# A sixth PSUM bank for the scan's input, an earlier skip product, and a new order of the scan units

## The chip, the cores and the metric

The kernel runs on all 8 cores of one Trainium2 chip, each core on its own four images with all the weights; the cores do not talk to each other. The metric is the device time of the slowest core in microseconds (us).

## What is computed

A small vision tower: patch embedding, then four Mamba layers (state size 16, inner width 384, 16 tokens per image, 64 tokens per core), then a mixture of eight experts, with norms between. The part that matters here is inside a Mamba layer:

```python
dt = softplus(einsum('btr,dr->btd', dt, dtw) + dtb)
A = -exp(A_log)
dA = exp(einsum('btd,dn->btdn', dt, A))
dBu = (dt * xc)[..., None] * Bs[:, :, None, :]
def step(h, inp):
    dA_t, dBu_t, C_t = inp
    h = dA_t * h + dBu_t
    y = einsum('bdn,bn->bd', h, C_t)
    return (h, y)
y = ys + xc * Dp          # the skip term
y = y * silu(z)
```

## The kernel before

The 384 inner channels lie as three groups of 128 partitions; 64 tokens times 3 groups make 192 columns. The 16 states are dealt out as eight **units** of two states, so a unit is 128 x 384. Each layer runs, for every unit, five kinds of steps, and four tuples at the head of the file write out by hand in which order each engine takes them:

- D (ScalarE, `decay`): dA of a unit. For units 0, 4 and 7 straight from dt by six small activations; for the others one activation of the product that GpSimd made before (A, `times_A`).
- the scan's input u*B: for units 0 and 1 a product on VectorE (B, `times_B`) from B rows that TensorE has broadcast into a PSUM bank (`B_rows`); for the other six an outer product on TensorE, a pair of units at a time (P, `outer_pair`; pair 0 is units 2 and 3, pair 1 units 4 and 5, pair 2 units 6 and 7). The outer products need u transposed, which ScalarE copies out of PSUM (V, `u_copy`).
- S (VectorE, `scan`): one scan instruction of 384 columns; unit 7, the last, in two halves.
- C: the product with C, on VectorE for units 5, 6 and 7 (`times_C`, straight from the C rows in PSUM), on GpSimd for units 0 to 4, from copies that ScalarE makes in three pieces (K, `C_copy`).
- Y (TensorE, `y_sum`): four matmul instructions that add a unit's product into the sum over the states in psY. The sum begins with the skip term (`y_skip`), a product of xc and D.

When all units are in, VectorE gates the sum (`gate_y`), TensorE projects it, and the norm and the next layer follow.

The scan's inputs lie in a ring of PSUM banks. There are five, psX2, psZ, the second bank of psB, psO and the first bank of psC, taken in turn by the position of the unit in the scan order. The first bank of psC also holds C rows, so whoever writes there waits for the C copies; a bank used a second time waits for the scan that read it the first time. The first bank of psB holds the B rows and is not in the ring.

Before the scans, TensorE adds |x| and the logarithm in `softplus_sum`, then issues `B_rows`, `u_transposes`, `C_rows`, `y_skip` and one matmul of zeros (`add_zeros`), in this order, and then PE_ORDER. Semaphores order everything between engines and also within VectorE. Matmuls in fp32 appear in the trace as two instructions each.

Of the kernel before, what the change touches and what calls it, by code (L numbers as in the profile page):

```python
# [17 lines left out]
D = 192  # L18
# [5 lines left out]
B = 32  # L24
BC = B // CORES
NTOK = BC * T
C = DI // 128
# [15 lines left out]
CT = C * NTOK  # L43
# [4 lines left out]
NU = (2,) * 8  # L48
UNITS = len(NU)
U0 = tuple(sum(NU[:i]) for i in range(UNITS))  # L50
DTA_ACT = (0, 4, 7)
PE_PAIRS = ((2, 3), (4, 5), (6, 7))
CB_GROUPS = ((0, 1), (2, 3), (4,))
ACT_ORDER = (("D", 0), ("V", 0), ("D", 1), ("D", 3), ("K", 0), ("K", 1), ("D", 2), ("D", 5), ("K", 2), ("D", 4),
             ("D", 6), ("D", 7))
DVE_ORDER = (("B", 0), ("B", 1), ("S", 0), ("S", 1), ("S", 3), ("S", 2), ("S", 5), ("C", 5), ("S", 4), ("S", 6),
             ("C", 6), ("S", 7), ("C", 7))
POOL_ORDER = (("A", 1), ("A", 3), ("A", 2), ("A", 5), ("C", 0), ("C", 1), ("A", 6), ("C", 3), ("C", 2), ("C", 4))
PE_ORDER = (("P", 0), ("P", 1), ("P", 2), ("Y", 0), ("Y", 1), ("Y", 5), ("Y", 3), ("Y", 2), ("Y", 6), ("Y", 4),
            ("Y", 7))  # L60


def units_of(order, step):
    return [i for s, i in order if s == step]


DTA_POOL = units_of(POOL_ORDER, "A")
B_ORDER, SCAN_ORDER = units_of(DVE_ORDER, "B"), units_of(DVE_ORDER, "S")
P_ORDER, Y_ORDER = units_of(PE_ORDER, "P"), units_of(PE_ORDER, "Y")
NB_DVE = sum(NU[i] for i in B_ORDER)  # L70
NB_PE = (NST - NB_DVE) // 2
HC_DVE, HC_POOL = units_of(DVE_ORDER, "C"), units_of(POOL_ORDER, "C")
DECAY_ORDER, CB_ORDER = units_of(ACT_ORDER, "D"), units_of(ACT_ORDER, "K")
NPOOL = sum(NU[i] for i in HC_POOL)


# [2 lines left out]
CONV_ORDER = ((0, 0), (1, 0), (2, 0), (1, 1), (3, 0), (2, 1), (1, 2), (3, 1), (2, 2), (3, 2))  # L79

SPLIT = SCAN_ORDER[-1]
SCANS = UNITS + NU[SPLIT] - 1
YC_DVE = len(HC_DVE) + NU[SPLIT] - 1
CONV_DVE = units_of(CONV_ORDER, 0)
# [3 lines left out]
BUSY = dict(tok=12, tok_T=1, in_first=2, x_proj=0, abs=2, softplus=0, uT=1, norm=3, in_proj=0, hT=13, logits=2)  # L88
# [5 lines left out]
def tower_program(nc, patches, tok_w, tok_b, in_w, xp_w, dt_w, out_w, lngb, gtok, smalls, a_log,  # L94
# [9 lines left out]
    with ctx:  # L104
# [68 lines left out]
        uT = sb("uT", [128, C, 128])  # L173
        hs = sb("hs", [128, NST * CT])
        Cb = sb("Cb", [128, NPOOL, NTOK])
        yg = sb("yg", [128, C, NTOK])
# [44 lines left out]
        psC = pb("psC", [128, 2, 512])  # L221

        psX2, psZ = pb("psX2", [128, 512]), pb("psZ", [128, 512])

        psB = pb("psB", [128, 2, 512])

        psY, psO = pb("psY", [128, 512]), pb("psO", [128, 512])
# [6 lines left out]
        y_in = psY[:, 0:CT].rearrange("p (c n) -> p c n", c=C)  # L234
        bT_out = psO[0:NTOK, 0:2 * NB_PE]
        uT_out = psO[:, 0:C * 128].rearrange("p (c n) -> p c n", c=C)
        ring = (psX2, psZ, psB[:, 1, :], psO, psC[:, 0, :])
        RING = len(ring)
        B_all, C_all = psB.rearrange("p b n -> p (b n)"), psC.rearrange("p b n -> p (b n)")
        NB = 512 // NTOK  # L240

# [11 lines left out]
            return buf[:, U0[i] * CT:(U0[i] + NU[i]) * CT]  # L253

        def dBu(i):
            return ring[SCAN_ORDER.index(i) % RING][:, 0:NU[i] * CT]

        def by_state(ap, i):
            return ap.rearrange("p (n c t) -> p c n t" if i == SPLIT else "p (c n t) -> p c n t", c=C, n=NU[i])

# [21 lines left out]
        B_mm, C_mm, Cb_done = sem("B_mm"), sem("C_mm"), sem("Cb_done")  # L282
# [3 lines left out]
        uB_done, scan_done = sem("uB_done"), sem("scan_done")  # L286
# [25 lines left out]
        with nc.Block() as block:  # L312
# [49 lines left out]
            def _(pe):  # L362
# [63 lines left out]
                def softplus_sum(l):  # L426

                    pe.wait_ge(xabs_done, l + 1)
                    pe.matmul(dt_in, ident[:, :], xabs[:, :, :], start=False, stop=False, skip_group_check=True)
                    keep_busy(BUSY["softplus"])  # L430
                    pe.wait_ge(lnw_done, l + 1)
                    pe.matmul(dt_in, ident[:, :], lnw[:, :, :], start=False, stop=True,  # L432
                              skip_group_check=True).then_inc(sum_mm, 1)
# [12 lines left out]
                def outer_pair(l, j):  # L446

                    pe.wait_ge(uT_done, l + 1)
                    pe.wait_ge(Bd_done, l + 1)
                    q = max(SCAN_ORDER.index(i) for i in PE_PAIRS[j])  # L450
                    if q >= RING - 1:

                        pe.wait_ge(Cb_done, len(CB_GROUPS) * l + 2)
                    if q >= RING:
                        pe.wait_ge(scan_done, SCANS * l + q - RING + 1)
                    for c in range(C):
                        for h, i in enumerate(PE_PAIRS[j]):
                            rows = slice(h * NTOK, (h + 1) * NTOK)
                            mm = pe.matmul(by_state(dBu(i), i)[:, c, :, :], uT[rows, c, :], Bd[rows, 2 * j:2 * j + 2, :],  # L459
                                           start=True, stop=True, skip_group_check=True)  # L460
                    mm.then_inc(dBu_mm, 1)
# [8 lines left out]
                def B_rows(l):  # L470
                    pe.wait_ge(bc_lo, l + 1)
                    if l == 0:
                        pe.wait_ge(sel_done, 1)
                    broadcasts(B_all, 0, NB_DVE, B_mm)
# [4 lines left out]
                def y_skip(l):  # L479

                    pe.wait_ge(xd_done, l + 1)
                    pe.matmul(psY[:, 0:CT], ident[:, :], xd[:, :, :].rearrange("p c n -> p (c n)"),
                              start=True, stop=False, skip_group_check=True)

                def y_sum(l, i):
# [4 lines left out]
                    for n in range(NU[i]):  # L490
                        if i == SPLIT and n > 0:
                            pe.wait_ge(hC_dve, YC_DVE * l + HC_DVE.index(i) + 1 + n)
# [53 lines left out]
                def add_zeros(n):  # L546

                    for i in range(n):
                        pe.matmul(psY[:, CT:512], zeros[:, :], zeros[:, 0:1].to_broadcast([128, 512 - CT]), start=False,
                                  stop=False, skip_group_check=True)  # L550
# [5 lines left out]
                for l in range(LAYERS):  # L556
                    pe.wait_ge(ld_in[l], 16)
                    in_proj_conv(l)
                    in_proj_gate(l)
                    if l == 0:  # L560
                        pe.wait_ge(ld_xp, 32)
                    else:
                        pe.wait_ge(ld_lay[l], LDLAY)
                    keep_busy(BUSY["x_proj"])
                    x_proj(l)
                    if l < LAYERS - 1:
                        gain_rows(l)
                    if l == LAYERS - 1:
                        keep_busy(BUSY["abs"])
                    softplus_sum(l)  # L570
                    B_rows(l)
                    u_transposes(l)
                    C_rows(l)
                    y_skip(l)
                    add_zeros(BUSY["uT"])
                    for step, i in PE_ORDER:
                        dict(P=outer_pair, Y=y_sum)[step](l, i)
                    out_proj(l)
                    if l == LAYERS - 1:
                        residual_transposes()  # L580
                    if l < LAYERS - 1:
                        residual_in(l)
                        keep_busy(BUSY["norm"])
                        norm_out(l)
                        keep_busy(BUSY["in_proj"])
# [88 lines left out]
            def _(act):  # L674
# [102 lines left out]
                for l in range(LAYERS):  # L777
# [6 lines left out]
                    if l < LAYERS - 1:  # L784
                        gain_copy(l)
                    for step, i in ACT_ORDER:
                        dict(D=decay, K=C_copy, V=u_copy)[step](l, i)
# [43 lines left out]
            def _(dve):  # L831
# [42 lines left out]

                def times_B(l, i):
                    n0, n = U0[i], NU[i]
                    q = SCAN_ORDER.index(i)
                    dve.wait_ge(B_mm, l + 1)
                    dve.wait_ge(z_done, l + 1)
                    if q >= RING:  # L880
                        dve.wait_ge(scan_done, SCANS * l + q - RING + 1)
                    dve.tensor_tensor(by_state(dBu(i), i), u[:, :, :].unsqueeze(2).to_broadcast([128, C, n, NTOK]),
                                      B_all[:, state_cols(n0, n)].rearrange("p (n t) -> p n t", n=n).unsqueeze(1)
                                      .to_broadcast([128, C, n, NTOK]), ALU.mult).then_inc(uB_done, 1)
# [92 lines left out]
                for l in range(LAYERS):  # L977
# [8 lines left out]
                    dve.wait_ge(u_done, l + 1)  # L986
                    for step, i in DVE_ORDER:
                        dict(B=times_B, S=scan, C=times_C)[step](l, i)
# [105 lines left out]
            def _(pool):  # L1094
# [73 lines left out]
                for l in range(LAYERS):  # L1168
# [3 lines left out]
                    split_parts(l)  # L1172
                    for step, i in POOL_ORDER:
                        dict(A=times_A, C=times_C)[step](l, i)
# [65 lines left out]
```

## Time and profile before

| | |
|---|---|
| three runs | 131.04, 131.10, 131.28 us, median 131.1 |
| profiled execution | 131.74 us, span of its slowest core (core 5) 130.0 us |
| spans of the other cores | 128.2 to 129.3 us, granted clock 0.996 to 1.000 |
| busy, share of the span | TensorE 89%, VectorE 64%, ScalarE 52%, GpSimd 42% |
| chain that ended last | TensorE 54%, VectorE 18%, issue 11%, ScalarE 8%, DMA 5% |

The span runs from the first to the last instruction of a core; the execution's time is longer by what lies around it. A layer takes about 22.5 us, and the stretch from its first scan to the last y sum about 9.8 us of it. Durations in a timeline run from an instruction's start to its end; two instructions of one engine can overlap, so the step from start to start is shorter than the duration.

### The profile page before, as it was taken

The page shows a single profiled execution, that of the slowest core. Times are in us where ns is not written, and L with a number is a line of the kernel's source. Part 1 is how long each engine was busy: PE and PEld are TensorE (multiplying, and loading weights), DVE is VectorE, ACT ScalarE, POOL GpSimd, SP SyncE. Part 2 cuts the span into 40 slices and gives each one's busy share as a digit, 9 for nine tenths or more (in the row PEclk, how much of TensorE's full clock was granted, in tenths as well). Part 3 has the DMA queues.
Part 4 walks back from the last instruction along what each step waited for, and adds up shares of the span by engine and source line. Part 5 has one row for each costly group of instructions (what it writes and reads, how often), then busy time and mean ns, then how long its engine had stood idle before and what let it go on. Part 6 is the DMA issues. An engine that isn't in the chain of part 4 may idle for free.

```text
span 130.0 us, 2645 instructions; the slowest of 8 cores (128.2 to 130.0 us)
## 1 busy us (share of the span) xinstructions
PE 116.0 (89%) x918; PEld 83.4 (64%) x918; DVE 82.9 (64%) x219; ACT 67.0 (52%) x194; POOL 54.4 (42%) x85
## 2 busy tenths in 40 slices
PE   7989989988898999889899988979998999999970
PEld 2248857975785788588579848747984434647840
DVE  6606479985546999354799936479973569825121
ACT  3004789800776981277698137769802265508101
POOL 4001489934128994413899342489930000000000
PEclk9999999999999999999999999999999999999999
DMA  2975999100029399999999999995000000000000
GB/s 57 249 165 111 234 243 223 51 3 0 3 39 270 60 228 212 241 275 275 253 271 268 249 242 255 239 227 167 4 0 0 5 0 0 0 5 0 0 0 15
DMA packets 8068, 16.70 MB, mean 129 GB/s; under 512 B 1948, under 2 KB 4440, under 8 KB 8056
## 3 DMA queue, kind: packets, MB, share of 16 engines
q1 hardware_dynamic: 7256, 16.22, 51.5%
q10 hardware_dynamic: 800, 0.32, 1.4%
q8 instruction: 7, 0.11, 0.4%
q14 instruction: 5, 0.04, 0.1%
HBM read 16.49 MB, written 0.05 MB: 127 GB/s over the span
## 4 chain that ended last, share of the span: by engine, by line
PE 54%; DVE 18%; issue 11%; ACT 8%; DMA 5%; DVEq 0%; SPq 0%; ACTq 0%
DVE hs L894 12%; PE psY L494 7%; PE psY L636 6%; DMA tokw_sb<-in_tok_w_dram 5%; ACT dA L713 5%; PE psZ L380 4%; PE psO L506 4%; PE psC L380 3%; PE psY L544 3%; PE psX L416 3%; PE psC L616 2%; PE psB L616 2%; DVE hs L915 2%; PE psX L432 2%; PE psB L403 2%
## 5 line engine op out<-in xcount | busy, mean ns | idle before, releaser
L494 PE MATMUL psY<-hs,ident 128*128 128x192 f32 x128 | 23.5, 336 | 1.0 <-DVE hs L915 1.0
L494 PEld LDWEIGHTS psY<-hs,ident 128*128 128x128 f32 x128 | 20.4, 189 | 3.5 <-DVE hs L915 2.2
L713 ACT ACTIVATE dA<-dt,na_sb 128x60 f32<-128x60 f32 x72 | 18.2, 334 | 3.3 <-DVE dt L873 3.3
L1133 POOL TENSOR_TENSOR hs<-hs,Cb 128x384 f32<-128x384 f32 x20 | 19.4, 994 | 0.0
L1124 POOL TENSOR_TENSOR dtA<-dt,na_sb 128x384 f32<-128x384 f32 x20 | 16.6, 851 | 0.7 <-POOL BCs L1107 0.7
L544 PE MATMUL psY<-zeros 128*128 128x512 bf16 x41 | 12.9, 454 | 1.0 <-DVE zeros L955 1.0
L719 ACT ACTIVATE dA<-dtA 128x360 f32<-128x360 f32 x20 | 9.1, 496 | 2.3 <-POOL dtA L1124 2.3
L743 ACT ACTIVATE squares<-psO 64x192 f32<-64x192 f32 x3 | 1.0, 324 | 14.9 <-PE psO L506 14.9
L636 PE MATMUL psY<-wo_sb,hs 128*64 128x192 f32 x96 | 8.5, 329 | 0.0
L544 PEld LDWEIGHTS psY<-zeros 128*128 128x128 bf16 x41 | 4.3, 114 | 5.8 <-issue 3.0
L894 DVE TENSOR_TENSOR_SCAN hs<-dA,psX 128x384 f32<-128x384 f32 x8 | 7.6, 950 | 0.5
L459 PE MATMUL psB<-Bd,uT 64*128 64x128 f32 x48 | 7.5, 289 | 0.0
L636 PEld LDWEIGHTS psY<-wo_sb,hs 128*64 128x64 f32 x96 | 6.6, 137 | 1.3 <-issue 0.5
L894 DVE TENSOR_TENSOR_SCAN hs<-dA,psZ 128x384 f32<-128x384 f32 x8 | 7.4, 927 | 0.0
L804 ACT ACTIVATE dA<-hb 128x384 f32<-128x384 f32 x8 | 4.1, 520 | 6.4 <-DVE hb L1023 6.2
L1158 POOL TENSOR_TENSOR xd<-xc,sm_sb 128x192 f32<-128x192 f32 x4 | 2.0, 510 | 10.7 <-ACT xc L686 10.7
L506 PE MATMUL psO<-outw_sb,yg 128*64 128x192 f32 x24 | 4.6, 330 | 1.6 <-DVE yg L923 1.6
L380 PE MATMUL psZ<-xT,inw_sb 96*128 96x128 f32 x48 | 6.0, 275 | 0.0
L459 PEld LDWEIGHTS psB<-Bd,uT 64*128 64x128 f32 x48 | 5.9, 187 | 0.0
L380 PEld LDWEIGHTS psZ<-xT,inw_sb 96*128 96x128 f32 x48 | 5.7, 192 | 0.0
L850 DVE SCALAR_TENSOR_TENSOR acc<-psC,sm_sb,acc 128x60 f32<-128x60 f32 (+2 forms) x24 | 5.5, 270 | 0.3
L915 DVE TENSOR_TENSOR hs<-hs,psC 128x384 f32<-128x384 f32 x8 | 4.4, 555 | 1.5 <-DVE hs L894 0.5
(187 smaller groups left out, 245.5 us busy)
## 6 DMA issues: line engine op xcount, KB each, us to landing
wo_sb<-in_wo_dram SPq DMA_DIRECT2D x8, 576.0 KB, 16.8
wia_sb<-in_wi_dram SPq DMA_DIRECT2D x8, 288.0 KB, 14.2
inw_sb<-in_in_w_dram SPq DMA_DIRECT2D x3, 576.0 KB, 7.9
bi_sb<-in_bi_dram SPq DMA_DIRECT2D x2, 768.0 KB
wib_sb<-in_wi_dram SPq DMA_DIRECT2D x16, 96.0 KB, 14.9
outw_sb<-in_out_w_dram SPq DMA_DIRECT2D x4, 288.0 KB, 5.8
xpw_sb<-in_xp_w_dram SPq DMA_DIRECT2D x4, 192.0 KB
wia_sb<-in_wi_dram SPq DMA_DIRECT2D x8, 96.0 KB, 14.3
```

Source lines behind the costliest of these rows:

```text
L380: return pe.matmul(dst, inw_sb[:, l % 2, k, e * 128:(e + 1) * 128], xT[:, l, k, :], start=(k == 0), stop=(k == 1))
L459: mm = pe.matmul(by_state(dBu(i), i)[:, c, :, :], uT[rows, c, :], Bd[rows, 2 * j:2 * j + 2, :], start=True, stop=True, skip_group_check=True)
L494: mm = pe.matmul(y_in, ident[:, :], by_state(unit(hs, i), i)[:, :, n, :], start=False, stop=last, skip_group_check=True)
L506: mm = pe.matmul(psO[0:NTOK, 0:D], yg[:, c, :], outw_sb[:, l, c, :], start=(c == 0), stop=(c == C - 1))
L544: pe.matmul(bank[:, :], zeros[:, :], zeros[:, 0:1].to_broadcast([128, 512]), start=True, stop=True)
L636: mm = pe.matmul(down[o * NTOK:(o + 1) * NTOK, :], hgT[:, p % 2, f, o * NTOK:(o + 1) * NTOK], wo_sb[:, 2 * p + o, f, :], start=(p == 0 and ...
L713: a = act.activation(seqs(by_state(unit(dA, i), i)[:, c, n, :])[:, :, 1:T], seqs(dt[:, c, :])[:, :, 1:T], ACT.Exp, scale=na_sb[:, l, c, U0 ...
L719: act.activation(seqs(unit(dA, i))[:, :, 1:T], seqs(unit(dtA, i))[:, :, 1:T], ACT.Exp).then_inc(dA_done, 1)
L894: dve.tensor_tensor_scan(unit(hs, i), unit(dA, i), dBu(i), 0.0, ALU.mult, ALU.add).then_inc(scan_done, 1)
L915: dve.tensor_tensor(by_state(unit(hs, i), i), by_state(unit(hs, i), i), C_all[:, state_cols(n0, n)].rearrange("p (n t) -> p n t", n=n).uns ...
L1124: pool.tensor_tensor(by_state(unit(dtA, i), i), dt[:, :, :].unsqueeze(2).to_broadcast([128, C, n, NTOK]), na_sb[:, l, :, n0:n0 + n].unsque ...
L1133: pool.tensor_tensor(by_state(unit(hs, i), i), by_state(unit(hs, i), i), Cb[:, U0[i]:U0[i] + n, :].unsqueeze(1).to_broadcast([128, C, n, N ...
```

## The change

- The ring gets a sixth bank, the one of the B rows. Which bank a unit takes is now a table (`SLOTS`). The outer product that writes the bank of the B rows waits for both u*B products of the layer; the waits for the C copies and for a reused bank are worked out for each unit of a pair instead of for its later one.
- Units are scanned in the order 0 1 3 5 2 4 6 7 (before: 0 1 3 2 5 4 6 7). The C product of unit 5 stays at the eighth place on VectorE and so comes behind the scan of unit 2.
- ScalarE, GpSimd and TensorE take their steps in other orders.
- `y_skip` moves to just behind `softplus_sum`; the matmul of zeros is dropped.

```diff
-ACT_ORDER = (("D", 0), ("V", 0), ("D", 1), ("D", 3), ("K", 0), ("K", 1), ("D", 2), ("D", 5), ("K", 2), ("D", 4),
+ACT_ORDER = (("D", 0), ("V", 0), ("D", 1), ("K", 0), ("D", 3), ("K", 1), ("D", 5), ("D", 2), ("K", 2), ("D", 4),
              ("D", 6), ("D", 7))
-DVE_ORDER = (("B", 0), ("B", 1), ("S", 0), ("S", 1), ("S", 3), ("S", 2), ("S", 5), ("C", 5), ("S", 4), ("S", 6),
+DVE_ORDER = (("B", 0), ("B", 1), ("S", 0), ("S", 1), ("S", 3), ("S", 5), ("S", 2), ("C", 5), ("S", 4), ("S", 6),
              ("C", 6), ("S", 7), ("C", 7))
-POOL_ORDER = (("A", 1), ("A", 3), ("A", 2), ("A", 5), ("C", 0), ("C", 1), ("A", 6), ("C", 3), ("C", 2), ("C", 4))
-PE_ORDER = (("P", 0), ("P", 1), ("P", 2), ("Y", 0), ("Y", 1), ("Y", 5), ("Y", 3), ("Y", 2), ("Y", 6), ("Y", 4),
+POOL_ORDER = (("A", 1), ("A", 3), ("A", 5), ("A", 2), ("C", 1), ("C", 3), ("A", 6), ("C", 2), ("C", 0), ("C", 4))
+PE_ORDER = (("P", 0), ("P", 1), ("P", 2), ("Y", 1), ("Y", 3), ("Y", 5), ("Y", 2), ("Y", 0), ("Y", 6), ("Y", 4),
             ("Y", 7))
...
+CB_BANK0 = max(CB_ORDER.index(g) for g, us in enumerate(CB_GROUPS) if U0[us[0]] < 512 // NTOK) + 1
...
+SLOTS = (0, 1, 2, 3, 4, 0, 5, 1)
+SLOT_B, SLOT_C = 4, 5
...
-        ring = (psX2, psZ, psB[:, 1, :], psO, psC[:, 0, :])
-        RING = len(ring)
+        ring = (psX2, psZ, psB[:, 1, :], psO, psB[:, 0, :], psC[:, 0, :])
...
-            return ring[SCAN_ORDER.index(i) % RING][:, 0:NU[i] * CT]
+            return ring[SLOTS[SCAN_ORDER.index(i)]][:, 0:NU[i] * CT]
...
-                    q = max(SCAN_ORDER.index(i) for i in PE_PAIRS[j])
-                    if q >= RING - 1:
-
-                        pe.wait_ge(Cb_done, len(CB_GROUPS) * l + 2)
-                    if q >= RING:
-                        pe.wait_ge(scan_done, SCANS * l + q - RING + 1)
+                    for q in [SCAN_ORDER.index(i) for i in PE_PAIRS[j]]:
+                        if SLOTS[q] == SLOT_B:
+                            pe.wait_ge(uB_done, len(B_ORDER) * (l + 1))
+                        if SLOTS[q] == SLOT_C:
+                            pe.wait_ge(Cb_done, len(CB_GROUPS) * l + CB_BANK0)
+                        if SLOTS[q] in SLOTS[:q]:
+                            pe.wait_ge(scan_done, SCANS * l + SLOTS.index(SLOTS[q]) + 1)
...
                     softplus_sum(l)
+                    y_skip(l)
                     B_rows(l)
                     u_transposes(l)
                     C_rows(l)
-                    y_skip(l)
-                    add_zeros(BUSY["uT"])
...
-                    q = SCAN_ORDER.index(i)
...
-                    if q >= RING:
-                        dve.wait_ge(scan_done, SCANS * l + q - RING + 1)
```

## Rows read from the trace of the kernel before

**Rows 1.** The chain of waits, third layer: start us, us, engine, tile, line
```profile
72.94 2.23 PE psY L494 x12
```

**Rows 2.** VectorE's timeline, third layer: start us, us, engine, line, operation, count
```profile
65.33 0.95 DVE L894 TENSOR_TENSOR_SCAN hs<-dA,psX 128x384 f32<-128x384 f32 x1
66.20 0.93 DVE L894 TENSOR_TENSOR_SCAN hs<-dA,psZ 128x384 f32<-128x384 f32 x1
67.16 0.95 DVE L894 TENSOR_TENSOR_SCAN hs<-dA,psB 128x384 f32<-128x384 f32 x1
68.03 0.93 DVE L894 TENSOR_TENSOR_SCAN hs<-dA,psO 128x384 f32<-128x384 f32 x1
68.87 0.93 DVE L894 TENSOR_TENSOR_SCAN hs<-dA,psC 128x384 f32<-128x384 f32 x1
69.93 0.55 DVE L915 TENSOR_TENSOR hs<-hs,psC 128x384 f32<-128x384 f32 x1
...
71.27 0.93 DVE L894 TENSOR_TENSOR_SCAN hs<-dA,psZ 128x384 f32<-128x384 f32 x1
72.33 0.55 DVE L915 TENSOR_TENSOR hs<-hs,psC 128x384 f32<-128x384 f32 x1
...
73.26 0.53 DVE L899 TENSOR_TENSOR_SCAN hs<-dA,psB 128x192 f32<-128x192 f32 x1
73.71 0.59 DVE L911 TENSOR_TENSOR hs<-hs,psC 128x192 f32<-128x192 f32 x2
```

**Rows 3.** The scans of line 894, unit 3's group: count, ns min/median/max, first and last start
```profile
L894 DVE TENSOR_TENSOR_SCAN hs<-dA,psB x4: 954/954/955, 21.5 to 89.7; 128x384 f32<-128x384 f32 x4
```

**Rows 4.** TensorE's timeline, third layer
```profile
62.68 0.59 PE L432 MATMUL psX<-lnw,ident 128*128 128x192 f32 x2
...
63.75 0.29 PE L465 MATMUL psB<-BCs,selb 128*128 128x64 bf16 x4 [0.48 <-POOL BCs L1107]
...
65.47 0.57 PE L482 MATMUL psY<-xd,ident 128*128 128x192 f32 x2
...
66.10 0.37 PE L459 MATMUL psO<-Bd,uT 64*128 64x128 f32 x1
...
66.77 0.27 PE L459 MATMUL psB<-Bd,uT 64*128 64x128 f32 x1
...
67.25 0.37 PE L459 MATMUL psC<-Bd,uT 64*128 64x128 f32 x1
```

**Rows 5.** ScalarE's timeline, third layer
```profile
65.20 0.47 ACT L724 ACTIVATE uT<-psO 128x384 f32<-128x384 f32 x1
65.57 0.88 ACT L719 ACTIVATE dA<-dtA 128x360 f32<-128x360 f32 x2
66.36 0.63 ACT L729 ACTIVATE Cb<-psC 128x256 f32<-128x256 f32 x2
66.89 0.89 ACT L719 ACTIVATE dA<-dtA 128x360 f32<-128x360 f32 x2
...
69.92 0.50 ACT L719 ACTIVATE dA<-dtA 128x360 f32<-128x360 f32 x1 [0.58 <-POOL dtA L1124]
```

**Rows 6.** GpSimd's timeline, third layer
```profile
63.87 3.32 POOL L1124 TENSOR_TENSOR dtA<-dt,na_sb 128x384 f32<-128x384 f32 x4 [0.17 <-POOL BCs L1107]
...
64.78 1.62 POOL L1124 TENSOR_TENSOR dtA<-dt,na_sb 128x384 f32<-128x384 f32 x2
...
67.15 1.95 POOL L1133 TENSOR_TENSOR hs<-hs,Cb 128x384 f32<-128x384 f32 x2
...
69.85 2.92 POOL L1133 TENSOR_TENSOR hs<-hs,Cb 128x384 f32<-128x384 f32 x3
```

**Rows 7.** Stretch: us, busy PE, PEld, DVE, ACT, POOL, clock, DMA share, GB/s
```profile
65.70:74.90 9.20, 8.76 (x71) 7.50 (x70) 8.90 (x14) 5.56 (x20) 7.07 (x8) 1.00 1.04 259
```

**Rows 8.** TensorE's timeline: filler matmuls of line 544 at the start and in the last layer
```profile
0.97 5.30 PE L544 MATMUL psY<-zeros 128*128 128x512 bf16 x12 [0.97 <-DVE zeros L955]
...
99.38 2.99 PE L544 MATMUL psY<-zeros 128*128 128x512 bf16 x13
```

## The prediction, made before the changed kernel was timed
> **What bounds the kernel now.** I read the views from the coarse one to the fine ones. First the chain of waits, to see which engine ends a layer: it runs through the scans on VectorE, then through twelve matmul instructions of the y sums, 2.23 us, behind which the gating stands [rows 1]. The part that the change touches is thus on the chain twice, as VectorE's scans and as TensorE's tail behind them; what is hidden beside them earns nothing. Then VectorE's timeline in the third layer [rows 2]. The reader is to look at starts, not durations. A scan lasts 0.93 to 0.95 us, but the next one starts 0.87 us (65.33 to 66.20) or 0.84 us (68.03 to 68.87) after it, because the tail of one overlaps the head of the next. Two places break that rhythm. Unit 3's scan starts 0.96 us behind unit 1's. The C product of unit 5 starts 1.06 us behind the scan of unit 5, and that of unit 6 1.06 us behind unit 6's: each needs the whole result of the instruction just ahead of it. The third view is the four scans of unit 3 over the whole run: all last 954 ns, the last at 89.7 us [rows 3], where the scan in the same rhythm lasts 0.93 [rows 2]; so the break is in all four layers and I multiply by four. Then TensorE, ScalarE and GpSimd around these points [rows 4, 5, 6], to see what each break waits for and what would be late next.
>
> Unit 3's scan needs its outer product. Pair (2, 3) starts at 66.10 and its last matmul runs from 66.77 to 67.04; the scan starts at 67.16 [rows 2, 4]. That is the wait. The decay of unit 3 was done by 66.45, the two of 65.57 taken together [rows 5].
>
> **Part 1: the skip product.** It issues two matmul instructions, 0.57 us together [rows 4], from between the C rows and the outer products to the place behind the logarithm's sum. The zero-adding matmul behind it goes. At the new place TensorE is idle: the sum starts at 62.68 and lasts 0.59, the B rows wait for GpSimd until 63.75 [rows 4]. The pair takes about 2 x 0.17 us of issue, from some 63.0 to 63.4, and its last result falls near 63.7. Cost 0; without that cover it would be at most 0.34 us. What was removed lets pair (2, 3) start when the copy of u is there: 65.20 + 0.47 = 65.67 [rows 5]. From a release to the matmul I take 0.05 to 0.23 us (0.23 is what lies between the end of the C copies, 66.36 + 0.63 = 66.99, and the next pair's records near 67.21 to 67.25 [rows 4, 5]), so the pair starts at 65.72 to 65.90 and ends, 0.94 later as now, by 66.66 to 66.84. It also gets a new wait, for both u*B products on VectorE, since unit 2 now writes the bank of the B rows. They stand ahead of unit 0's scan, which starts at 65.33, and overlap it by 0.08 at most [rows 2], so they are done by 65.41 and that wait is over before the other. If it were not, the pair, both later pairs and all y sums would queue behind it.
>
> **Part 2: the rhythm of the scans.** Unit 3's scan is now limited only by unit 1's: 66.20 + 0.845 = 67.05 instead of 67.16, and it runs without a restart. The order becomes 0, 1, 3, 5, 2, then the C product of unit 5, now with unit 2's scan between it and its operand. From unit 1's scan to that product there are four steps. Today they are 0.96 + 0.87 + 0.84 + 1.06 = 3.73 us [rows 2]. The new ones are four independent steps. A scan followed by an independent product is in the trace too, with half the length: the second half scan of unit 7, 0.53 us long, has the next product 0.45 us behind it (73.26 to 73.71) [rows 2], the same 0.08 of overlap as between scans. So 4 x 0.845 = 3.38, a gain of 0.35 us. Its bounds: if the product had to wait for the scan's end, as behind a stall, 1.06 stays and the gain is 0.14; nothing supports more than 0.36. I take 0.35. Behind it nothing changes order on VectorE: unit 6's product starts 2.40 us later (69.93 to 72.33), still directly behind its scan, so at 71.98.
>
> The rule that speaks against this: the Trainium skill, VectorE: DVE Perf Modes, section "The DRAIN you can't avoid", says that each operation's pipeline flush keeps the next from starting until the pipe is empty, and that a semaphore costs nothing extra. Read so, moving the product away from its operand is worth nothing. The trace disagrees: 0.84 between starts against a length of 0.93, and 1.06 only where the operand is awaited [rows 2]. I keep it as a rival.
>
> **Part 3: what must keep up.** Pair (4, 5) must now serve unit 5's scan at 67.89, one step earlier than today. It loses its wait for the C copies and waits only for unit 0's scan (ended 66.28 [rows 2]), so it follows pair (2, 3) directly: start 66.5 to 66.9, end 67.5 to 67.85. In time, with little to spare at the late bound. ScalarE: the first C copy moves ahead of unit 3's decay. The two copies take 0.53 us of issue (66.36 to 66.89), so one delays that decay by 0.27, to end near 66.72, before 67.05 [rows 5]. Unit 5's decay takes unit 2's old place, 66.89 to 67.4, before 67.89. It needs the third GpSimd product, which ends near 63.87 + 3.32 x 3/4 = 66.36, with its overlap 66.4 [rows 6]. Unit 6's decay at 69.92 to 70.42 waits for GpSimd [rows 5]; unit 6's scan will want it at 71.27 - 0.35 = 70.92.
>
> GpSimd does the same ten products. The first C product there is now unit 1's, wanted at 67.15 [rows 6], while unit 1's scan ends at 66.20 + 0.93 = 67.13 [rows 2]; the signal makes it start about 0.06 late, and a restart perhaps 0.12 more: behind its own wait the first of the four products has the next 0.91 behind it (63.87 to 64.78), the others take (67.15 - 64.78) / 3 = 0.79 [rows 6]. Today the last three C products run from 69.85 and take 2.92, so the last but one ends near 71.8 [rows 6]. In the new order that is unit 0's: 71.8 to 72.0. The last, unit 4's, ends near 72.8 to 72.95; its y sum comes second in the tail.
>
> TensorE's tail: unit 6's y sum starts 0.06 after unit 6's product has ended, 72.94 behind 72.33 + 0.55 [rows 1, 2], so it could start at 72.59. Unit 0's y sum stands in front: from 71.86, four instructions at (2.23 - 0.33) / 11 = 0.17 us [rows 1], to about 72.6. Level, so I take 0.01 off: 0.34 per layer. The tail of twelve is unchanged, unit 4's sum wants its product at 73.3, unit 7's parts come 0.35 earlier with the rest.
>
> The removed stall goes over into the next layer as it is: gating, projection and norm hang on the tail [rows 1]. Sum: 4 x 0.34 = 1.36 us. The profiled execution took 131.74 us with a span of 130.0, which would become 128.6; that execution lies 0.64 above the median of the runs shown, 131.1, from which I subtract: 131.1 - 1.36 = 129.74, and I say 129.8.
>
> **The rivals.**
> (a) GpSimd late: with both delays, 0.18 us, unit 0's y sum holds TensorE until 72.7 or 72.8 and costs about 0.10 per layer. Gain 4 x 0.24 = 0.96: 130.1 to 130.2. For it: GpSimd is busy from 63.87 to 69.10 and from 69.85 to 72.77 [rows 6], with unit 6's product between, so nothing absorbs a delay. Against it: back-to-back sums need no restart.
> (b) The pipe empties behind each scan whoever follows, the skill's rule. As a mechanism of this kernel: the product of unit 5 keeps its 1.06 and only unit 3's wait goes, 4 x 0.11 to 0.14 = 0.44 to 0.56: 130.6 to 130.7. The rows speak against it.
> (c) The gain is turned into a new wait at unit 5's scan. Today pair (4, 5) starts at 67.25 [rows 4], only 0.12 behind the end of unit 1's scan and 0.26 behind the C copies; if something tied to unit 1's scan, and not the copies, released it, it ends near 68.2 again, unit 5's scan slips from 67.89 to 68.25, and the layer gains 0.35 - 0.36: no change, 131.1. Against it: the only scan it waits for ended at 66.28.
> (d) The one that ends slower: TensorE's clock. The stretch of the scans is granted 1.00 with TensorE busy 8.76 of 9.20 us [rows 7]. The change takes a matmul out and spreads the sums: each of the five y sums before the tail now waits for its own product, with idle stretches of 0.1 to 0.4 us by the ends worked out above. If the clock fell to the lower level, 1.2 GHz, in one layer's tail, its matmuls take twice as long: the twelve fillers at the start of the run take 5.30 / 12 = 0.44 us each, the thirteen later ones 2.99 / 13 = 0.23 [rows 8], about the ratio of its two levels, 1.2 and 2.4 GHz. The tail's 2.23 us grows by up to 2.2: 129.74 + 2.2 = 131.9. It decides as soon as more than 1.36 / 2.2, some six tenths, of one tail run slow. Against it: idle time in this stretch grows only from 0.44 to about 1 us of 9.
>
> **How the numbers follow.** Forecast 0.61, (a) 0.12, (b) 0.06, (c) 0.08, (d) 0.06, and 0.07 for mixtures, mostly small gains. What a measurement of this kernel can tell from no change is about 0.2%, 0.26 us. Faster: 0.61 + 0.12 + 0.06 + 0.06 = 0.85; same: (c) and a little of the mixtures, 0.09; slower: (d), 0.06. The forecast's own range is 129.5 to 130.1 (gains of 0.25 to 0.40 per layer). The whole range leaves out (c) and (d), 0.14, and reaches to (b): up to 130.7; below, to 129.3, for a rhythm slightly better and the spread of the runs.
>
> **What would show it.** In the changed kernel's third layer: unit 3's scan 0.85 behind unit 1's and 0.93 long; unit 5's product 0.85 behind unit 2's scan; 3.38 from unit 1's scan to that product; the tail's start 0.06 behind unit 6's product and 6.4 us behind unit 1's scan, where it is 6.74 now; pair (4, 5) ended before unit 5's scan; granted clock 1.00. The prediction is wrong if a scan waits for a pair or a decay, if TensorE is still in unit 0's y sum when unit 6's product ends, or if the product behind unit 2's scan starts over 0.95 us after it.

## The result, and the profile of the changed kernel

The changed kernel took 129.74 us in the median of four runs (129.52 to 129.96), the kernel before 131.11 (131.04 to 131.28). The ratio is 0.9887, 95% interval 0.9867 to 0.9907: 1.37 us off 131.11, clearly more than the 0.2% that can be told from no change. The profiled execution took 129.81 us, its slowest core's span is 128.0.

VectorE's timeline of the changed kernel in the third layer answers to [rows 2]. The scans in order are those of units 0, 1, 3, 5 and 2, then unit 5's product; further down unit 6's scan and product. The last row is the gating.

```profile
64.12 0.95 DVE L893 TENSOR_TENSOR_SCAN hs<-dA,psX 128x384 f32<-128x384 f32 x1
64.99 0.93 DVE L893 TENSOR_TENSOR_SCAN hs<-dA,psZ 128x384 f32<-128x384 f32 x1
65.84 0.93 DVE L893 TENSOR_TENSOR_SCAN hs<-dA,psB 128x384 f32<-128x384 f32 x1
66.68 0.93 DVE L893 TENSOR_TENSOR_SCAN hs<-dA,psO 128x384 f32<-128x384 f32 x1
67.53 0.93 DVE L893 TENSOR_TENSOR_SCAN hs<-dA,psB 128x384 f32<-128x384 f32 x1
68.37 0.53 DVE L914 TENSOR_TENSOR hs<-hs,psC 128x384 f32<-128x384 f32 x1
...
69.68 0.93 DVE L893 TENSOR_TENSOR_SCAN hs<-dA,psC 128x384 f32<-128x384 f32 x1
70.74 0.56 DVE L914 TENSOR_TENSOR hs<-hs,psC 128x384 f32<-128x384 f32 x1
...
73.62 0.48 DVE L922 TENSOR_TENSOR yg<-psY,sz 128x64 f32<-128x64 f32 x3 [0.25 <-PE psY L497]
```

The reader is to see that the four steps from unit 1's scan to unit 5's product are now 0.85, 0.84, 0.85 and 0.84, together 3.38 us where they were 3.73 [rows 2]. Unit 6's product, which still stands directly behind its scan, is still 1.06 behind it. The scans of line 893 over the whole run say the same of all layers: those that read the psB banks (units 3 and 2) last 927 ns in the median, where unit 3's lasted 954 [rows 3].

```profile
L893 DVE TENSOR_TENSOR_SCAN hs<-dA,psB x8: 926/927/929, 20.9 to 89.7; 128x384 f32<-128x384 f32 x8
```

TensorE's timeline of the changed kernel, against [rows 4]: the sum, the skip product, the B rows, pair (2, 3), and the first matmuls of pairs (4, 5) and (6, 7).

```profile
61.48 0.59 PE L434 MATMUL psX<-lnw,ident 128*128 128x192 f32 x2
61.91 0.49 PE L485 MATMUL psY<-xd,ident 128*128 128x192 f32 x2
62.55 0.29 PE L468 MATMUL psB<-BCs,selb 128*128 128x64 bf16 x4 [0.16 <-POOL BCs L1106]
...
64.52 0.94 PE L462 MATMUL psB<-Bd,uT 64*128 64x128 f32 x12
65.29 0.28 PE L462 MATMUL psX<-Bd,uT 64*128 64x128 f32 x1
...
66.07 0.34 PE L462 MATMUL psC<-Bd,uT 64*128 64x128 f32 x1
```

The skip product fills idle time: the B rows still start with their release from GpSimd, and what was 0.48 us of idle ahead of them [rows 4] is 0.16. Pair (2, 3) starts 0.40 us behind unit 0's scan instead of 0.77.

ScalarE and GpSimd of the changed kernel, against [rows 5] and [rows 6]: the copy of u, the first C copy, unit 3's decay, unit 6's decay; the four A products, the first two C products, the last three.

```profile
64.00 0.47 ACT L726 ACTIVATE uT<-psO 128x384 f32<-128x384 f32 x1
...
64.76 0.36 ACT L731 ACTIVATE Cb<-psC 128x256 f32<-128x256 f32 x1
65.03 0.49 ACT L721 ACTIVATE dA<-dtA 128x360 f32<-128x360 f32 x1
...
68.78 0.50 ACT L721 ACTIVATE dA<-dtA 128x360 f32<-128x360 f32 x1 [0.64 <-POOL dtA L1123]
```
```profile
62.67 3.32 POOL L1123 TENSOR_TENSOR dtA<-dt,na_sb 128x384 f32<-128x384 f32 x4 [0.17 <-POOL BCs L1106]
66.00 1.96 POOL L1132 TENSOR_TENSOR hs<-hs,Cb 128x384 f32<-128x384 f32 x2
...
68.70 2.92 POOL L1132 TENSOR_TENSOR hs<-hs,Cb 128x384 f32<-128x384 f32 x3
```

Last the chain of waits of the changed kernel and its busy times, against [rows 1] and [rows 7].

```profile
70.72 2.88 PE psY L497 x16
...
73.62 0.36 DVE yg L922 x2
```
```profile
64.50:73.30 8.80, 8.63 (x68) 7.28 (x68) 8.67 (x14) 5.56 (x20) 7.11 (x8) 1.00 1.04 274
```

The chain now goes through 16 y-sum instructions instead of 12: unit 0's four stand ahead of the tail with no gap. They start at 70.72, just behind GpSimd's product of unit 0, the second of its last three, which ends near 70.65 by the row above. Before them the chain runs over earlier y sums back to GpSimd's products, no longer over the scans. From the first scan to the gating the third layer took 75.19 - 65.33 = 9.86 us before and takes 73.62 - 64.12 = 9.50: 0.36 per layer, 1.44 in four. All eight cores show it in every layer: 9.86 to 9.88 us before and 9.49 to 9.51 after in the second to the fourth, 10.28 to 10.30 and 9.90 to 9.91 in the first.

### The profile page after: what moved, and what is told of

The parts are those of the page before. It is cut to its first block, busy times and chain, and to the rows that moved or that the text cites. A ratio compares the mean times of both kernels' runs of the same rounds, so it can differ in the third digit from the quotient of the medians.

```text
span 128.0 us, 2633 instructions; the slowest of 8 cores (126.4 to 128.0 us)
## 1 busy us (share of the span) xinstructions
PE 116.9 (91%) x914; PEld 83.1 (65%) x914; DVE 82.0 (64%) x219; ACT 67.0 (52%) x194; POOL 54.6 (43%) x85
## 4 chain that ended last, share of the span: by engine, by line
PE 66%; issue 8%; DVE 8%; POOL 7%; ACT 5%; DMA 4%; DVEq 0%; POOLq 0%; ACTq 0%
PE psY L497 17%; PE psY L638 6%; POOL dtA L1123 5%; DMA tokw_sb<-in_tok_w_dram 4%; PE psZ L382 4%; PE psO L509 4%; PE psC L382 3%; PE psY L547 3%; DVE hs L893 3%; PE psX L418 3%; POOL hs L1132 2%; PE psB L618 2%; PE psC L618 2%; PE psO L372 2%; PE psX L434 2%
## 5 line engine op out<-in xcount | busy, mean ns | idle before, releaser
L497 PE MATMUL psY<-hs,ident 128*128 128x192 f32 x128 | 26.0, 343 | 0.8
L893 DVE TENSOR_TENSOR_SCAN hs<-dA,psB 128x384 f32<-128x384 f32 x8 | 7.4, 928 | 0.0
L382 PE MATMUL psC<-xT,inw_sb 96*128 96x128 f32 x32 | 4.5, 284 | 0.7 <-DVE xT L952 0.7
L509 PEld LDWEIGHTS psO<-outw_sb,yg 128*64 128x64 f32 x24 | 3.0, 136 | 3.1 <-issue 2.7
```

Source lines behind the costliest of these rows:

```text
L382: return pe.matmul(dst, inw_sb[:, l % 2, k, e * 128:(e + 1) * 128], xT[:, l, k, :], start=(k == 0), stop=(k == 1))
L497: mm = pe.matmul(y_in, ident[:, :], by_state(unit(hs, i), i)[:, :, n, :], start=False, stop=last, skip_group_check=True)
L509: mm = pe.matmul(psO[0:NTOK, 0:D], yg[:, c, :], outw_sb[:, l, c, :], start=(c == 0), stop=(c == C - 1))
L893: dve.tensor_tensor_scan(unit(hs, i), unit(dA, i), dBu(i), 0.0, ALU.mult, ALU.add).then_inc(scan_done, 1)
```

## The experiments

All ratios are to runs of the kernel before on the same chip (131.6 to 131.7 us there); "layer" is the time from the third layer's first scan to its gating in the profile. The changed kernel was run again beside some of them:

> The changed kernel itself, unedited, beside the others on the same chip, to compare with the experiments: ratio to the kernel before 0.987 to 0.991 as measured first.

| run | ratio (95% interval) | layer, us |
|---|---|---|
| kernel before | 1 | 9.86 |
| changed kernel, again | 0.9884 (0.9849 to 0.9920) | 9.50 |
| skip product moved, zeros dropped, alone | 0.9966 (0.9948 to 0.9984) | 9.73 |
| zeros dropped, alone | 0.9948 (0.9928 to 0.9968) | 9.74 |
| changed kernel, skip product and zeros back | 0.9939 (0.9920 to 0.9958) | 9.62 |
| changed, unit 5's product behind its own scan | 1.0023 (0.9999 to 1.0046) | 10.02 |
| the same, GpSimd's units 0 and 2 swapped | 0.9955 (0.9932 to 0.9977) | 9.73 |
| changed, five banks | 1.0364 (1.0327 to 1.0401) | 10.64 |
| changed, five banks, TensorE filled | 1.0245 (1.0206 to 1.0284) | 10.64 |
| sixth bank alone | 1.0002 (0.9980 to 1.0024) | 9.87 |
| changed, GpSimd's and TensorE's orders of before | 0.9870 (0.9837 to 0.9902) | 9.48 |
| changed, unit 6's decay on ScalarE | 0.9830 (0.9798 to 0.9861), again 0.9835 (0.9806 to 0.9864) | 9.34 |

**The skip product and the zeros.** Three runs: both moves alone on the kernel before, the zeros alone, and both undone in the changed kernel. The diff is that of the first; the second has only its last line, the third is its reverse.

```diff
                     softplus_sum(l)
+                    y_skip(l)
                     B_rows(l)
...
-                    y_skip(l)
-                    add_zeros(BUSY["uT"])
```

> Kernel before, with only the skip product moved behind the logarithm's sum and the matmul of zeros dropped; banks and orders as before. My theory: pair (2, 3) starts 0.3 to 0.4 us earlier, unit 3's scan starts 0.845 us behind unit 1's instead of 0.96 and lasts 0.93, so a layer gains 0.11 + 0.03 = 0.14 us and the run 0.55: 130.55 us. The product of unit 5 stays 1.06 behind its scan. Rival, that the pair was not what the scan waited for: 131.1, no change.

> Kernel before, with only the matmul of zeros dropped; the skip product stays between the C rows and the outer products. My theory: pair (2, 3) starts 0.10 to 0.15 us earlier, which already takes it out of unit 3's way (it is only 0.11 late), so the gain is nearly that of moving both: 0.4 to 0.55 us, 130.55 to 130.7. If a pair cannot start sooner behind the skip product, whatever stands between, 131.1 and the skip product's place is what counts.

> Changed kernel with the skip product and the matmul of zeros back at their old places; six banks and new orders stay. Theory A, VectorE still sets the end of a layer: unit 3's scan is 0.11 to 0.14 us late again and everything behind it, so 4 x 0.14 = 0.55 is lost: 130.3 us. Theory B, what the changed kernel's trace suggests: TensorE is in unit 0's y sum until about 0.1 us after unit 6's product, so most of the delay is hidden there and at most 0.05 per layer is lost: 129.75 to 129.95.

Measured: gains of 0.45 us and 0.68 us, and a ratio 0.0052 above the changed kernel's, a loss of about 0.7 us. Expected were 0.55, 0.4 to 0.55 and, by the first theory, 0.55; distances of 0.2 us are within the intervals. TensorE of the run with both moves has pair (2, 3) here, with unit 0's scan at 65.16; that with the zeros alone has it here, with unit 0's scan at 65.28:

```profile
65.56 0.37 PE L459 MATMUL psO<-Bd,uT 64*128 64x128 f32 x1
```
```profile
65.93 0.37 PE L459 MATMUL psO<-Bd,uT 64*128 64x128 f32 x1
```

So the pair starts 0.40 and 0.65 us behind that scan, against 0.77 before, and both are early enough: unit 3's scan is 0.84 or 0.85 behind unit 1's in both. The step needed was 0.11 us, and the dropped matmul of zeros alone gives 0.12. With both back in the changed kernel the wait is there again, VectorE's timeline:

```profile
65.67 0.93 DVE L894 TENSOR_TENSOR_SCAN hs<-dA,psZ 128x384 f32<-128x384 f32 x1
66.63 0.95 DVE L894 TENSOR_TENSOR_SCAN hs<-dA,psB 128x384 f32<-128x384 f32 x1
```

and it costs the full 0.12 per layer. My second theory there, that TensorE's work on unit 0's sum would hide most of a delay on VectorE, fell: what is hidden is paid back, because unit 6's y sum now waits for its product and its first instruction takes longer, about 0.1 us. The chain shows the block of 16 at 2.98 us instead of 2.88:

```profile
71.42 2.98 PE psY L497 x16
```

**The product behind its own scan.**

```diff
-DVE_ORDER = (("B", 0), ("B", 1), ("S", 0), ("S", 1), ("S", 3), ("S", 5), ("S", 2), ("C", 5), ("S", 4), ("S", 6),
+DVE_ORDER = (("B", 0), ("B", 1), ("S", 0), ("S", 1), ("S", 3), ("S", 5), ("C", 5), ("S", 2), ("S", 4), ("S", 6),
              ("C", 6), ("S", 7), ("C", 7))
```

> Changed kernel with the C product of unit 5 put back directly behind unit 5's own scan, ahead of unit 2's; all else stays. My theory: the product starts 1.06 us behind the scan, VectorE is 0.21 us later from there on, of which TensorE's unit 0 sum hides about 0.1 while the tail then pays a restart of 0.1: 0.2 per layer, 130.5 us. Rival, each operation waits for an empty pipe whoever it is: the order does not matter, 129.75 us and the product 0.93 or more behind whichever scan it follows.

Measured 1.0023, no faster than the kernel before and 1.8 us slower than the changed one, where 0.75 was forecast. VectorE's step is as forecast, unit 5's scan at 67.94 and its product 1.07 behind it; but then GpSimd stands for 0.49 us:

```profile
67.94 0.93 DVE L893 TENSOR_TENSOR_SCAN hs<-dA,psO 128x384 f32<-128x384 f32 x1
69.01 0.56 DVE L914 TENSOR_TENSOR hs<-hs,psC 128x384 f32<-128x384 f32 x1
69.48 0.95 DVE L893 TENSOR_TENSOR_SCAN hs<-dA,psB 128x384 f32<-128x384 f32 x1
```
```profile
70.50 2.91 POOL L1132 TENSOR_TENSOR hs<-hs,Cb 128x384 f32<-128x384 f32 x3 [0.49 <-DVE hs L893]
```

Unit 2's scan is 0.7 us later, GpSimd's next product waits for it, and the last y sums wait for GpSimd. I had counted VectorE's 0.21 alone. To part the two I swapped units 0 and 2 on GpSimd and in the y sums:

> The run with unit 5's product directly behind its scan again, but with units 0 and 2 swapped in GpSimd's C products and in TensorE's y sums, so that GpSimd does not wait for unit 2's scan. In the first form of this experiment GpSimd waited 0.49 us for that scan and a layer became 0.5 us longer. Theory: the 1.06 step remains and costs VectorE 0.21 us; with GpSimd on time a layer is 0.1 to 0.2 us longer than in the changed kernel, so the ratio to the kernel before is 0.993 to 0.996. Rival, that the step on VectorE alone cost the whole 0.45 per layer: ratio about 1.002 again.

Measured 0.9955, within the forecast. GpSimd's last three products start with no gap and the layer is 9.73, that is 0.23 longer than in the changed kernel. Unit 6's product on VectorE comes 0.24 us later (71.34 - 64.48 = 6.86 behind the first scan, 6.62 in the changed kernel); TensorE's sum ahead of unit 6's hides 0.12 of it, and the restart of unit 6's sum adds 0.10. The rest of the first form's loss was the wait on GpSimd. The rival of the emptied pipe is out: the product starts 0.84 behind the scan ahead of it when that is another unit's, and 1.06 when it is the one that it needs.

The two parts of the change add up to its 0.36 us per layer. Unit 3's wait is 0.13 (9.86 to 9.73, in the run with both moves alone). The place of unit 5's product is 0.23 (9.73 in this run, which has the rest of the change apart from the swapped units, to 9.50).

**The sixth bank.** Alone on the kernel before, and taken out of the changed one. The diff is that of the second:

```diff
-SLOTS = (0, 1, 2, 3, 4, 0, 5, 1)
-SLOT_B, SLOT_C = 4, 5
+SLOTS = (0, 1, 2, 3, 4, 0, 1, 2)
+SLOT_B, SLOT_C = 5, 4
...
-        ring = (psX2, psZ, psB[:, 1, :], psO, psB[:, 0, :], psC[:, 0, :])
+        ring = (psX2, psZ, psB[:, 1, :], psO, psC[:, 0, :])
```

> Kernel before with only the sixth bank and the waits worked out per unit; old orders, skip product and zeros at their old places. My theory: pair (4, 5) no longer waits for the C copies and starts earlier, but its units are scanned 0.8 us or more after it has ended already, so nothing moves: 131.1 us. Rival, that the later pairs hold anything up today: faster by up to 0.3.

> Changed kernel with the old ring of five banks, so that unit 2 writes the first bank of psC and pair (2, 3) waits for the C copies instead of the u*B products; new orders and the moved skip product stay. My theory: the pair starts about 0.2 us after the second C copy, which ends 0.8 us behind unit 1's scan's start, and ends 0.94 later, so unit 3's scan starts about 1.95 behind unit 1's instead of 0.85; 1.1 us per layer late, 0.1 of it hidden: 129.75 + 4.0 = about 133.8 us. Rival, that the sixth bank carries nothing and the order alone does it: 129.75.

Alone it gives nothing that can be measured, 1.0002, and the layer is 9.87. Without it the new order costs 4.8 us more than the kernel before, 2 us more than I had worked out. Unit 3's scan stood 1.98 us behind unit 1's on a core at full clock, as forecast (1.95). The rest is on other cores and in other layers. This is core 0 in the first layer: TensorE's timeline with the start of pair (2, 3); two matmuls of that pair a little later; the busy times of one microsecond, with the granted clock in the eighth column; and VectorE's scan of unit 3.

```profile
20.70 0.55 PE L462 MATMUL psC<-Bd,uT 64*128 64x128 f32 x1 [1.50 <-ACT Cb L731]
...
21.05 0.42 PE L462 MATMUL psC<-Bd,uT 64*128 64x128 f32 x1
...
21.26 0.42 PE L462 MATMUL psC<-Bd,uT 64*128 64x128 f32 x1
```
```profile
21.00:22.00 1.00, 1.00 (x12) 1.00 (x12) 0.00 (x0) 1.00 (x5) 0.78 (x1) 0.50 0.73 221
```
```profile
22.46 0.95 DVE L893 TENSOR_TENSOR_SCAN hs<-dA,psB 128x384 f32<-128x384 f32 x1 [1.77 <-PE psB L462]
```

TensorE waited 1.50 us for the C copies. Behind that the granted clock is 0.50, the lower level of 1.2 GHz, the pair's matmuls take 0.42 us instead of 0.27 and those into one bank follow each other in 0.21 us instead of 0.11, and unit 3's scan comes 2.69 us behind unit 1's. The same idle stretch in the second layer of the same core left the clock at 1.00. Four of the eight cores had a mean clock of 0.969 and spans of 134.3 to 134.6 us, the other four 0.993 to 0.997 and 131.6 to 132.7: 2 us of the run's time. Which cores it meets changes from one execution to the next, but in all seven the slowest core had 0.969 to 0.986 and a span of 134.3 to 135.3. To test that, the idle time was filled:

```diff
                     C_rows(l)
+                    add_zeros(8)
                     for step, i in PE_ORDER:
```

> The run with five banks and the new orders again, with eight zero-adding matmuls (about 1.1 us) between the C rows and the outer products, where TensorE idled 1.5 us and its clock was then granted 0.50 on some cores. Theory: the filler keeps the clock at 1.00, the pair still waits for the C copies, so what is left is the wait, 1.1 us per layer: ratio to the kernel before 1.020 to 1.026, about 2 us faster than the unfilled one (1.036). Rival, that the clock cost nothing and the wait was the whole: 1.036 again.

Measured 1.0245: 1.6 us of it came back, by adding work; in all executions all cores then had 0.990 to 1.000. What is left is the wait for the C copies: the layer is 10.64, as in the unfilled run where its clock was full.

**GpSimd's and TensorE's orders.** POOL_ORDER and PE_ORDER of the kernel before in the changed kernel:

> Changed kernel with GpSimd's and TensorE's orders of the kernel before; VectorE's and ScalarE's orders, six banks and the moved skip product stay. My theory: the last but one product on GpSimd is then unit 2's instead of unit 0's, at the same time, so the tail is the same: 129.75 us. Unit 5's decay then waits for the fourth GpSimd product and ends about 0.1 us ahead of its scan: if it is later than that, unit 5's scan waits and up to 0.1 per layer is lost, 130.1. Rival, that part of the gain came from these two orders: 130.3 or more.

Measured 0.9870, the same as the changed kernel within the intervals, and the layer is 9.48; unit 5's scan did not wait, it starts 0.85 behind unit 3's. These two orders carried nothing that can be measured. ScalarE's order was not taken back in a run of its own; the rows above show only that its decays came in time.

**A better version.** GpSimd and the y sums had become the chain, so I took a product from GpSimd:

```diff
-DTA_ACT = (0, 4, 7)
+DTA_ACT = (0, 4, 6, 7)
...
-POOL_ORDER = (("A", 1), ("A", 3), ("A", 5), ("A", 2), ("C", 1), ("C", 3), ("A", 6), ("C", 2), ("C", 0), ("C", 4))
-PE_ORDER = (("P", 0), ("P", 1), ("P", 2), ("Y", 1), ("Y", 3), ("Y", 5), ("Y", 2), ("Y", 0), ("Y", 6), ("Y", 4),
+POOL_ORDER = (("A", 1), ("A", 3), ("A", 5), ("A", 2), ("C", 1), ("C", 3), ("C", 0), ("C", 2), ("C", 4))
+PE_ORDER = (("P", 0), ("P", 1), ("P", 2), ("Y", 1), ("Y", 3), ("Y", 5), ("Y", 0), ("Y", 2), ("Y", 4), ("Y", 6),
             ("Y", 7))
```

> Changed kernel with the decay of unit 6 made on ScalarE from dt alone (six small activations) instead of from a GpSimd product, so GpSimd has one product less per layer; its C products are taken in the order 1 3 0 2 4 and the y sums in the order 1 3 5 0 2 4 6 7. Theory: the end of a layer is now set by GpSimd's last C products and the 16 y-sum instructions behind the last but one; 0.8 us less on GpSimd lets unit 4's sum go ahead of unit 6's, and the end is set by unit 7's product on VectorE: 0.25 to 0.3 us earlier per layer, 128.6 us. ScalarE's unit 6 decay ends about 69.55 where its scan wants it at 69.68 (changed kernel's third layer). Rival, that VectorE's chain alone sets the end: no change, 129.75; if ScalarE is late with unit 6 or 7: slower.

> The kernel with unit 6's decay made on ScalarE alone, beside the changed kernel on the same chip. Its trace showed 9.34 us from the first scan to the gating where the changed kernel has 9.50, so 4 x 0.16 = 0.64 us: its ratio to the kernel before is 0.005 below the changed kernel's. If its first, larger distance (0.0057 below) was chance, it is equal to the changed kernel.

Measured twice, 129.20 and 129.32 us; the second time beside 130.12 for the changed kernel, a ratio to the kernel before that is 0.0049 lower, about 0.65 us where I had forecast 1.15 at first. Its runs there took 129.15 to 129.50 us, those of the changed kernel 129.49 to 130.41. It beats both kernels. The chain in its third layer:

```profile
68.69 3.52 PE psY L497 x20
...
72.24 0.93 PE psY L497 x4
```

Twenty y-sum instructions run without a gap, then the last four wait for unit 7's product on VectorE, whose first half starts 8.00 us behind the first scan as in the changed kernel. From its end the four need 0.93 us, a restart included; the gain is 0.16 per layer where I had counted 0.25 to 0.3.

## Why the prediction was right, and the step that missed

**Size.** Forecast 129.8 (129.74 before rounding up), measured 129.74. The trace gives 0.36 per layer where the sum had 0.34, and the experiments find it in the two places that were named. That the totals agree this closely is partly luck: the interval of the measured gain is 1.22 to 1.74 us.

**The skip product at no cost:** shown. The run with both moves gains, and the sum itself is not delayed, since VectorE waits 0.46 us for it ahead of dt as it did before.

**Unit 3's wait:** shown. 0.85 behind unit 1's scan and 0.93 long, as forecast; put back, it costs 0.12 per layer. What I did not see is that dropping the zeros would do alone; the move of the skip product is only margin.

**The product of unit 5 with a scan between it and its operand:** shown, 0.84 instead of 1.06. The rule of the Trainium skill's VectorE: DVE Perf Modes, "The DRAIN you can't avoid", taken as forbidding any gain from order, is not borne out here. The same section adds "A next op that is not held starts earlier", which my prediction left out, and with that the trace agrees: an independent next instruction starts 0.08 us before the last has ended, a dependent one 0.13 behind it.

**What must keep up:** every deadline was met. Pair (4, 5) ended at 66.16, half a microsecond ahead of unit 5's scan; I had it up to 67.85 on the other trace's scale, 0.04 ahead. My late bound let pair (2, 3) start 0.23 us behind the copy of u, and it starts 0.05 behind it (64.00 + 0.47 = 64.47, then 64.52); and it let pair (4, 5) start only behind the end of pair (2, 3), while it starts 0.17 before that end (65.29 against 65.46). Unit 3's decay ended 0.32 ahead, 0.33 worked out, unit 6's 0.40 ahead, 0.50 worked out. Unit 1's C product on GpSimd started 0.08 behind its scan's end, with none of the 0.12 of restart that I allowed (1.96 us for two).

**The tail:** here a step missed, and two errors in it cancelled, which is luck. I expected unit 6's y sum 0.06 behind its product and named TensorE being still in unit 0's sum at that point as a sign of being wrong. It was: unit 6's product ended at 71.30, and its first y-sum instruction follows in the block of 16, near 71.48 (70.72 and four instructions), 6.49 us behind unit 1's scan instead of 6.40. But unit 6's sum then does not wait and pays no restart, so from there to the end takes 2.12 us instead of 2.23. The end of the layer came 8.61 us behind unit 1's scan, where 6.40 + 2.23 = 8.63 was forecast.

**The rivals.** (a) GpSimd late: the place was right, chain and all, but the delay of 0.18 us was 0.06 (the last three products start 68.70 - 64.99 = 3.71 behind unit 1's scan, 69.85 - 66.20 = 3.65 before). (b) refuted, above. (c) refuted: pair (4, 5) now starts at 65.29, before unit 1's scan has ended at 65.92. (d) did not come about in the changed kernel, whose clock is 1.00 in this stretch; I had expected TensorE's idle time there to grow from 0.44 to about 1 us, and it fell to 0.17, because the outer products lost their waits and unit 0's sum now runs into the tail. As a mechanism it is real, as the run with five banks shows, and there its size is 1.6 to 2 us. The slow fillers of [rows 8], from which I took the price of the lower level, do not show it by themselves, since the profile has a granted clock of 1.00 in both their stretches, the slow one and the fast one; the matmuls at 0.50 in the run with five banks do.

## What to carry to other kernels

Read an engine's timeline by the steps between starts: both steps that were longer than their neighbours here were waits for a result, and moving one independent instruction into the second took it out without changing any work. Before an instruction is moved, list who waits for everything that it displaces: 0.2 us on VectorE became 0.5 on GpSimd in one experiment. A bank that gives nothing alone can be what makes a new order possible.

## What the runs showed of the hardware

- The start-to-start step of a 384-column scan is 0.84 to 0.87 us before an instruction that does not need it and 1.06 before one that does; for a half scan of 192 columns the independent step is 0.45 us, with 0.53 of duration.
- After 1.50 us without a matmul the clock was granted 0.50 for more than 2 us on four of eight cores of one execution, in some layers and not in others with the same idle time. With eight filler matmuls, 1.26 us, and 0.40 us idle behind them, no core's mean clock was under 0.990.
- A y sum that starts behind a wait takes about 0.1 us longer than one that follows on: its first instruction lasts 0.43 us instead of 0.33, and the block of 16 takes 2.98 us with a second such start inside, 2.88 without.
- What stays open: outer products start 0.05 us behind the copy of u, but 0.25 behind the C copies in the kernel before (67.24 against 66.99; my prediction took this as 0.23). No run here tells why.
